# First layer of a four-layer graph network: TensorE finishes the next layer's product, ScalarE adds the layernorm constant, and 32 instead of 36 scatter batches lie there

**Trace summary.** One profiled execution on the slowest core, in us unless ns is written; L12 is line 12 of the kernel. 1 busy time (PEld: TensorE's weight loads), 2 busy tenths in 40 slices (PEclk: granted clock), 3 DMA queues, 4 the chain that ended last, 5 costly groups with the idle time before them and its releaser, 6 DMA issues. The chain is left out here.

```text
span 5187.6 us, 87634 instructions
## 1 busy us (share of the span) xinstructions
PE 3774.7 (73%) x17756; PEld 2581.4 (50%) x17757; DVE 3380.9 (65%) x10123; ACT 1428.3 (28%) x3423; POOL 2918.1 (56%) x2917
## 2 busy tenths in 40 slices
PE   0377777777677777389979988889899883555553
PEld 0266666666434444145546655555555552444442
DVE  5688888888798888343242234445444446788878
ACT  0255555555344434200000012222222221000012
POOL 1477777777367777777400007777777770333334
PEclk9955555665688888689989995555555555999996
DMA  5577777777532232088966636666666663655540
GB/s 104 154 249 250 248 247 248 247 249 254 164 97 87 87 92 91 10 183 199 180 182 205 204 113 171 177 174 179 174 176 177 175 168 59 174 143 142 143 106 25
DMA packets 1057791, 843.64 MB, mean 163 GB/s; under 512 B 546821, under 2 KB 952950, under 8 KB 1044160
## 3 DMA queue, kind: packets, MB, share of 16 engines
q1 hardware_dynamic: 785772, 597.52, 39.1%
q0 software_dynamic: 98096, 176.73, 13.3%
q10 hardware_dynamic: 173844, 68.53, 5.5%
HBM read 601.40 MB, written 167.28 MB: 148 GB/s over the span
## 5 line engine op out<-in xcount | busy, mean ns | idle before, releaser
L2303 POOL DMA_INDIRECT ring<-xl_rows,idx x896 | 895.2, 999 | 847.8 <-DVE idx L2382 575.0
L413 POOL DMA_INDIRECT ringa<-x_sign_pos,idxa x880 | 865.3, 983 | 301.6 <-issue 295.5
L965 POOL DMA_INDIRECT edge_counts<-edge_cnt,places x832 | 827.2, 994 | 359.9 <-issue 272.1
L2375 PE MATMUL zps<-We,eaT 64*128 64x128 f32 x1792 | 712.0, 499 | 0.0
L2649 PE MATMUL ops<-val,hot 128*128 128x200 f32 x1792 | 369.1, 350 | 273.5 <-DVE out L2668 243.1
L2373 PE MATMUL zps<-xr,hotT 128*128 x2688 | 455.2, 302 | 145.1 <-ACT hotT L2355 89.8
L2405 DVE TENSOR_TENSOR z<-zps,ring 128x512 f32<-128x512 f32 x224 | 154.9, 691 | 605.1 <-PE zps L2375 510.0
L2375 PEld LDWEIGHTS zps<-We,eaT 64*128 64x128 f32 x1792 | 448.6, 310 | 163.3 <-issue 145.7
L2616 POOL TENSOR_TENSOR val<-rows,val 128x512 f32<-128x512 f32 x224 | 235.0, 1050 | 508.4 <-ACT val L2635 377.6
L498 PE MATMUL sela<-hota,endsa 128*128 128x128 f32 x1760 | 399.3, 398 | 132.1 <-ACT endsa L439 117.6
L1890 PE MATMUL pss<-x3s,mats 128*128 128x385 bf16 x2401 | 403.4, 330 | 100.9 <-DMA mats<-edge_counts 95.9
(11 more groups left out here) (359 smaller groups left out, 5945.3 us busy)
## 6 DMA issues: line engine op xcount, KB each, us to landing
edge_counts<-zeroa SPq DMA_DIRECT2D x55, 1568.0 KB
matd<-edge_counts SPq DMA_DIRECT2D x12, 6272.0 KB
keyb<-edge_keys SPq DMA_DIRECT2D x50, 1216.0 KB
dstb<-dst_in_tile SPq DMA_DIRECT2D x112, 512.0 KB
xl_of_steps<-ring SPq DMA_DIRECT2D x224, 256.0 KB
rows<-xl_of_steps SPq DMA_DIRECT2D x224, 256.0 KB
reseta<-resets SPq DMA_DIRECT2D x110, 512.0 KB
dstba<-dst_in_tile_bf ACTq DMA_DIRECT2D x112, 256.0 KB
```

What stands on the lines that cost most here:

```text
L413: p.indirect_dma_start(out=ring[:, k, :], out_offset=None, in_=table, in_offset=bass.IndirectOffsetOnAxis(ap=idx[:, k:k + 1], axis=0)).the ...
L965: p.indirect_dma_start(out=g.M.rearrange("d s -> (d s)").unsqueeze(1), out_offset=bass.IndirectOffsetOnAxis(ap=g.place[:, c:c + 1], axis=0 ...
L2303: p.indirect_dma_start(out=ring[:, c, k, :], out_offset=None, in_=g.xl_rows[0:N, :], in_offset=bass.IndirectOffsetOnAxis(ap=idx[:, q * GS ...
L2375: ins = t.matmul(zk, eaT[:, c, k, :], g.We[:, :], start=False, stop=True)
```

**Old kernel.**

- median of 3 runs: 5190.69 us (5190.12 to 5192.56)
- time of the profiled execution: 5189.41 us
- its span from the first to the last instruction: 5187.6 us
- busy, share of the span: PE 73%, DVE 65%, POOL 56%, ACT 28%
- first put of the edge matrix starts at: 1438.77 us
- first_layer ends, dense_sum begins: about 2200 us
- dense_sum ends, dense_pass begins: about 2643 us

**Computes.**

```
x = layernorm(x + L0(x, ...))   # two graph convolutions with a segment max, width 512, then a product to 128
x = layernorm(x + L1(x, W1, b1, W2, src, dst))
x = layernorm(x + L2(x, edge_index))                  # segment sum
x = layernorm(x + L3(x, edge_index, edge_attr, ...))  # attention over edges
```

```
x1 = x @ W1.T + b1
x2 = x @ W2.T
deg = segment_sum(ones, dst)
agg = segment_sum(x2[src], dst)
return (x1 - x2) * deg + agg
```

**Patch.** In `first_layer`, PE makes x1 - x2 itself. Its product for block d is now four matmuls for each tile instead of one: yT with W1, the bias row of b1 by ones, yT with -W2 (a new tile `neg2`, made once by DVE), all three into columns 0 to 127, and yT with W2 into columns 128 to 255. ACT copies both halves out of PSUM, and waits for PE where it waited for DVE. DVE's two instructions for each tile go away. EPS is no longer added by DVE but is the bias operand of ACT's root. The bias rows get 128 columns more (four rows instead of three to load), and the 128-partition load of b1 goes away. `PUT1` is 32 instead of 36.

```diff
-PUT1 = 36
+PUT1 = 32
...
                         for j in J:
-                            dve_d.wait(s, d, "x12", j)
+                            pe_d.wait(s, d, "x12", j)
+                            s.activation(g.yflat[:, bass.ds((d * 2 + j) * F, F)], small[j][:, 0:F], ACT.Copy)
                             s.activation(g.accT[:, bass.ds((d * 2 + j) * P, P)], small[j][:, F:2 * F], ACT.Copy
                                          ).then_inc(act_d.sem, 1)
...
-                        s.activation(root[:, i, j:j + 1], mv[:, i, j, 1:2], ACT.Sqrt).then_inc(act.sem, 1)
+                        s.activation(root[:, i, j:j + 1], mv[:, i, j, 1:2], ACT.Sqrt, bias=eps[:, :]).then_inc(act.sem, 1)
...
-                            t.matmul(small[j][:, 0:2 * F], yT[:, j, :], w12[:, :, :].rearrange("p c f -> p (c f)"),
-                                     start=True, stop=True).then_inc(pe_d.sem, 1)
+                            t.matmul(small[j][:, 0:F], yT[:, j, :], w12[:, 0, :], start=True, stop=False)
+                            t.matmul(small[j][:, 0:F], one3[:, :], pieces[:, rowy], start=False, stop=False)
+                            t.matmul(small[j][:, 0:F], yT[:, j, :], neg2[:, :], start=False, stop=True)
+                            t.matmul(small[j][:, F:2 * F], yT[:, j, :], w12[:, 1, :], start=True, stop=True
+                                     ).then_inc(pe_d.sem, 1)
...
+                row(v.memset(eps[:, :], EPS))
+                v.wait_ge(s_w, 16 * len(loads))
+                row(v.tensor_scalar(neg2[:, :], w12[:, 1, :], -1.0, None, ALU.mult))
...
-                        ch.link(v.bn_aggr(mv[:, i, j, :], st[:, i, j, :]))
-                        v.tensor_scalar(mv[:, i, j, 1:2], mv[:, i, j, 1:2], EPS, None, ALU.add).then_inc(dve.sem, 1)
+                        v.bn_aggr(mv[:, i, j, :], st[:, i, j, :]).then_inc(dve.sem, 1)
...
-                    if d is not None:
-                        for j in J:
-                            pe_d.wait(v, d, "x12", j)
-                            to = g.yflat[:, bass.ds((d * 2 + j) * F, F)]
-                            ch["d"].link(v.tensor_tensor(to, small[j][:, 0:F], b1[:, :], ALU.add))
-                            v.tensor_tensor(to, to, small[j][:, F:2 * F], ALU.subtract).then_inc(dve_d.sem, 1)
```

More of the change, by code:

```diff
@@ L987, in first_layer @@
         w12 = m.sb("w12b", [P, 2, F])
-        rows, rest = m.sb("biasb", [3, 2 * DH + F]), m.sb("biasrestb", [3, 2, 2 * DH + F])
-        part = m.sb("biaspartb", [3, 3, 2 * DH + F], BF16)
-        pieces, one3 = m.sb("biaspiecesb", [3, 2 * DH + F], BF16), m.sb("ones3b", [3, P], BF16)
+        rows, rest = m.sb("biasb", [3, 2 * DH + 2 * F]), m.sb("biasrestb", [3, 2, 2 * DH + 2 * F])
+        part = m.sb("biaspartb", [3, 3, 2 * DH + 2 * F], BF16)
+        pieces, one3 = m.sb("biaspiecesb", [3, 2 * DH + 2 * F], BF16), m.sb("ones3b", [3, P], BF16)
         gain, shift = m.sb("gainb", [P, 2, KD]), m.sb("shiftb", [P, 2, KD])
-        b1 = m.sb("L1b1b", [P, F])
+        neg2, eps = m.sb("negw2b", [P, F]), m.sb("epsb", [P, 1])
         xs, xT = m.sb("xsb", [P, 2, F]), m.sb("xTb", [P, 2, P])
@@ L1015, in first_layer @@
         dve_b, dve_c = Events(m.sem("s_dvebb"), ["var2", "nm2"]), Events(m.sem("s_dvecb"), ["vary", "y"])
-        dve_d = Events(m.sem("s_dvedb"), ["x12"])
-        s_chain = {n: m.sem(f"s_chain{n}b") for n in "xabcd"}
-        LINKS = {"x": 1, "a": 6, "b": 6, "c": 8, "d": 2}
+        s_chain = {n: m.sem(f"s_chain{n}b") for n in "xabc"}
+        LINKS = {"x": 1, "a": 4, "b": 4, "c": 6}
         HEAD, TAIL = 4, HALF_TILES - 1
-        ROWS = 9
+        ROWS = 11
         row1, row2, rowc = slice(0, DH), slice(DH, 2 * DH), slice(2 * DH, 2 * DH + F)
+        rowy = slice(2 * DH + F, 2 * DH + 2 * F)
         loads = [(wrel1[:, :], a["Wrel1T"][:, :]), (wroot1[:, :], a["Wroot1T"][:, :]),
@@ L1024, in first_layer @@
                  (wcls[:, :, :], a["WclsT"].rearrange("(k p) o -> p k o", p=P)),
-                 (w12[:, 0, :], a["W1T"][:, :]), (w12[:, 1, :], a["W2T"][:, :]),
-                 (b1[:, :], a["L1_gnn_b1"].partition_broadcast(P))]
+                 (w12[:, 0, :], a["W1T"][:, :]), (w12[:, 1, :], a["W2T"][:, :])]
         bias = [(rows[:, row1], a["L0_gnn_brel1"].partition_broadcast(3)),
                 (rows[:, row2], a["L0_gnn_brel2"].partition_broadcast(3)),
-                (rows[:, rowc], a["L0_gnn_bcls"].partition_broadcast(3))]
+                (rows[:, rowc], a["L0_gnn_bcls"].partition_broadcast(3)),
+                (rows[:, rowy], a["L1_gnn_b1"].partition_broadcast(3))]
         for i in range(2):
@@ L1220, in _ @@
                                                in1=pieces[:, :], op0=ALU.mult, op1=ALU.add))
+                row(v.memset(eps[:, :], EPS))
+                v.wait_ge(s_w, 16 * len(loads))
+                row(v.tensor_scalar(neg2[:, :], w12[:, 1, :], -1.0, None, ALU.mult))
                 assert done[0] == 16 * len(bias) + ROWS
-                v.wait_ge(s_w, 16 * len(loads))
                 def body(x, a, b, c, d):
                     ch = {n: Chain(v, s_chain[n], 0 if it is None else it, LINKS[n])
-                          for n, it in zip("xabcd", (x, a, b, c, d))}
+                          for n, it in zip("xabc", (x, a, b, c))}
                     counted = [0]
@@ L1317, in body @@
                     count(8)
-                    for n, it in zip("xabcd", (x, a, b, c, d)):
+                    for n, it in zip("xabc", (x, a, b, c)):
                         if it is not None:
```

**Outcome.** Run time went down by 1.3%.

Median of the changed kernel: 5127.2 us (5125.6 to 5135.3, 4 runs), beside 5191.6 us for the kernel before on the same chip (5190.1 to 5201.2, 4 runs): 64.4 us less, and a ratio of 0.9869 (interval 0.9854 to 0.9884; the two medians by themselves give 0.9876, inside it). The forecast was 5115.4, so 75.3 us less, with a range of 5109 to 5127: the measured time lies at its upper end. The sign and the main mechanism came; about a seventh of the forecast gain didn't. The profiled execution took 5127.16 us.

The account below looks back on a forecast made before the run. POOL's list of puts was taken to bound the end of first_layer: 82.9 us gained there, 7.6 given back in dense_sum (late piece 23 5.8, slower matmuls 1.8), so -75.3 us, 5115.4 us; range 5109 to 5127.

Parts of the forecast that it names:

- POOL's list alone ends first_layer, and 64 puts fewer end it 82.9 us sooner, if the turns are done by then: End of first_layer: POOL's puts end at 2117.0 instead of 2199.9 us, with DVE and ACT through before that.
- DVE's turn gets 1.66 to 2.3 us shorter: Turns of first_layer: without block d and the EPS additions, DVE ends at 2078 us, or 2095 by the lower bound.
- What is added on PE and ACT is hidden: Turns of first_layer: 0.9 us more on PE and 0.6 on ACT fit into their idle time.
- In dense_sum the time is that of the list: piece 23 is late by POOL: dense_sum: piece 23 waits for batch 51's puts and is there at 2538.5 us; PE waits 6 us, or 19.
- the case that no piece before it is slow: dense_sum: if piece 20 isn't slow, PE arrives some 13 us earlier and waits 19 us, going on at 2538.5.
- Piece 24 needs the last put: 2542.7 + 2.2 = 2544.9, and with 6.14 + 2.2 us it is there at 2553.2, in time.: End of dense_sum: the last put lands 2.2 us after its end, so PE doesn't wait and ends at 2564.6.
- a slow piece at the end: Rival, chance 0.14: in dense_sum piece 24's issue takes 18.5 us instead of 6.14; PE ends 10 us later, 5125.
- For it speaks only the coincidence: Ground for the slow-piece rival in dense_sum: slow piece 20 was in flight when POOL's last put ended.
- Later stages as long as before: Behind dense_sum: stages keep their length, so all profit alike from its earlier end.

Follow-up runs that it names:

- the split alone: The kernel before with PUT1 = 32 instead of 36 and nothing else: 5148.7 us, ratio 0.9910.
- the edits alone: The changed kernel with PUT1 set back to 36, all edits to the turns kept: 5190.0 us, ratio 0.9985.
- the EPS part alone: The kernel before with PUT1 = 32 and EPS added by ACT, DVE keeping block d: 5124.9 us, run once.

**Why the prediction was right, and where it failed.**

- *POOL's list alone ends first_layer, and 64 puts fewer end it 82.9 us sooner, if the turns are done by then.* Right, and shown from both sides by the split alone and the edits alone. The puts ended 6.7 us sooner than forecast (2110.3), where 2 us had been allowed for, and the barrier then took 3.4 us more.
- *DVE's turn gets 1.66 to 2.3 us shorter.* It got 2.1 us shorter (52.5 / 25). The 0.21 us for an addition and its link were somewhat high; it measured 0.17.
- *What is added on PE and ACT is hidden.* Right: the two parts' gains add up, and the granted clock was 0.89, for 0.87 before. The four products of a tile take more than forecast, 1.12 us for 0.97 (1803.32 to 1805.56 for two tiles), still hidden. The wait of PE for ACT's copy, 54.8 us before, is gone from the list; the one for ACT's `xTb` grew. The rows are those of PE's waits in the turns of the kernel before (1500 to 2100 us) and of the one after (1500 to 2083):

```profile
PE smallb L1183 <- ACT acc L1117: 54.8, 21, 3.0
PE bigb L1158 <- ACT xTb L1125: 53.9, 21, 4.1
```

```profile
PE bigb L1159 <- ACT xTb L1126: 80.4, 21, 4.3
```

- *In dense_sum the time is that of the list: piece 23 is late by POOL.* Right: 16.67 us of wait, in the range of 6 to 20. That is near the 19 us given for the case that no piece before it is slow, and none was.
- *"Piece 24 needs the last put: 2542.7 + 2.2 = 2544.9, and with 6.14 + 2.2 us it is there at 2553.2, in time."* **This is the step that failed.** I took the same landing for every put, with 4 us as the upper bound. For batch 50 it measured at most 1.3 us. For the last put it measured 16.8 us, and PE's second wait of 12.7 us, with the slower matmuls behind it, is the missing gain. That the total came out as near as it did is in part luck: piece 23 began 5.4 us sooner than forecast, which hides a third of it. What stands in its place: the time from a put's end to its landing hangs on where its 128 values fall. Side by side in 256 bytes, 16.8; 64 or 2112 bytes apart, 1.2. The Trainium skill, "DMA: Bandwidth & Descriptors", section "Anatomy of one DMA — SWDGE (gpsimd) path", has about 2.0 us as the fixed cost of a DMA on this path. The ordinary batches lie on both sides of it (1.2 to 5.8 us), and the compact ones 10 us or more above it.
- *The rival "a slow piece at the end"* (5125, chance 0.14) was what came in time: it put piece 24 at 2565.6 and PE's end at about 2575, measured 2564.1 and 2574.2. The coincidence on which it rested was the cause: slow piece 20 and the end of the puts. But its form was only half right. Piece 24's issue took 7.30 us, not 18.5; it was late because the put before it was, not slow itself. With 16 compact puts more it was both.
- *"For it speaks only the coincidence"*: a piece of 24.15 us among others of some 12 us was the row to follow. The padding's places could have been read in the code: they belong to the two last puts, the only ones whose writes are laid out side by side.
- *Later stages as long as before.* Right within what they vary by: 2551.0 us in the profiled execution, for 2547.8 before, and 2547.6 to 2555.1 in all traces.

That the writes' places are the cause is shown: one line moves them, in both kernels, and by the ratios 13 to 19 us go with it in the kernel after (0.9869 to 0.9843 and 0.9833) and 15 in the one before. Why writes close by are slow is not shown. The Trainium skill, "DMA: Bandwidth & Descriptors", section "Specifications", says of transfers below 512 bytes that the DMA engine does a read-modify-write. All real puts write 2 bytes at a place, so that by itself tells no put from another. If two such writes hindered each other wherever they share 512 bytes, places 64 bytes apart would hurt too, since eight of them do. They didn't, so the unit in which such writes hinder each other is at most 64 bytes by these runs, if there is one. Distances between 2 and 64 bytes weren't tried.

The version to keep is the change with the padding's places spread: 5113.3 us, ratio 0.9843, some 13 us below the change alone; 32 or 33 batches make no difference. Whether the product part is worth keeping in it, no run shows: the EPS part alone ended the turns early enough.

**What to carry to other kernels.**

When two lists run side by side up to a barrier, an edit to the shorter one is worth nothing until work is moved off the longer one, and moving work is worth only the difference to the shorter one; price both ends before and after, look at who is late behind the barrier, and make the shorter list no shorter than the move needs. Give dummy writes (padding, masked edges, trash slots) places that lie 64 bytes or more apart: put side by side, 128 of them landed 15 us late here and held up another queue's transfers. And a single row among many alike that takes twice as long is worth an explanation before its neighbour is moved.

**What the runs showed of the hardware that I had not expected.**

- A put of 128 values of 2 bytes within 256 bytes landed 16.8 us after POOL was done with it, against 1.2 us with 64 bytes between the values. POOL itself shows 0.97 us for either.
- 64 puts of 128 values side by side in 512 bytes each stretched three transposes on SP's queue from some 12 us to 31, 52 and 21 us and cost the kernel 62 us.
- From the last put of first_layer to the first of dense_sum it was 3.4 us in the traces with 36 batches, 6.8 us in those with 32 and 8.1 us in the one with 33. This looks like time of POOL's own and not of the barrier: with the EPS part alone it was 6.79 us too, though the turns ended 3 us after the puts, and in the two traces where ACT was last by far, the first put of dense_sum came 1.5 us after ACT's end. I have no explanation.
- Matmuls that follow a wait of 8 to 35 us took 18.1 to 19.2 us for a piece of 98 instead of 16.2, so a wait of PE costs some 2 to 3 us more than its length. The granted clock shows why. These are the stretches ahead of the wait for piece 23, just behind it, and some us later, in the kernel after (columns as in the first table; the last three figures are the clock and the DMA's):

```profile
2500.00:2516.00 16.00, 16.00 (x99) 9.47 (x98) 4.96 (x20) 0.41 (x2) 12.33 (x13) 1.00 0.02 0
2533.00:2536.00 3.00, 2.95 (x10) 1.42 (x11) 0.00 (x0) 0.00 (x0) 2.19 (x3) 0.50 0.02 0
2540.00:2552.00 12.00, 11.40 (x70) 6.52 (x67) 2.92 (x13) 0.20 (x1) 0.00 (x0) 1.00 0.00 0
```

PE went into the wait at 1.00 (2.4 GHz), stood idle for 16.67 us and came out at 0.50 (1.2 GHz): ten matmuls took 3 us, where full speed does eighteen.
